# Expert stage: all bias rows of a pair copied into the accumulators by ScalarE, halves joined from the other accumulator

### What does this kernel compute?

```python
gate_scores = softmax(einsum('btd,ed->bte', x, Wg))
topk_val, topk_idx = top_k(gate_scores, 2)
comb = ...                       # normalised shares of the two experts of a token
for e in range(E):               # E = 8
    h = einsum('btd,hd->bth', x, W1[e]) + b1[e]      # 512 wide
    a, b = split(h, 2, axis=-1)
    g = a * sigmoid(b)
    eo = einsum('bth,dh->btd', g, Wo) + bo
    out = out + eo * comb[..., e:e + 1]
```

### Which lines change?

From the eleventh group on, ScalarE copies the bias into ps_a of the odd groups too, so that TensorE has no bias matmul left there. The low half goes to the SBUF tile half, the high half is scaled in place in ps_b, and the join reads ps_b and half. With that ps_a is free after its low half and ps_b after the join. ScalarE's order is new: each low bias is copied right behind a high gate, ahead of the rounding of the next inputs for the even groups.

```diff
--- before.py
+++ after.py
@@ -1792,14 +1792,16 @@
                 if i == 0:
                     pe.wait_ge(s["xT_hi_ready"], k + 1)
                     pe.wait_ge(s["xT_lo_ready"], k + 1)
-                if j >= 2:
-                    pe.wait_ge(s["glu_ready"], j - 1)
-                if j < FIRST_SEED or i == 1:
+                if j < FIRST_SEED:
+                    if j >= 2:
+                        pe.wait_ge(s["glu_a"], j - 1)
                     bias(ps_a[j % 2], low)
                 else:
-                    pe.wait_ge(s["low_seeded"], k - FIRST_SEED // 2 + 1)
+                    pe.wait_ge(s["low_seeded"], j - FIRST_SEED + 1)
                 expert(ps_a[j % 2], low, k, i, s["a_ps"])
                 if j < FIRST_SEED:
+                    if j >= 2:
+                        pe.wait_ge(s["glu_ready"], j - 1)
                     bias(ps_b[j % 2], high)
                 else:
                     pe.wait_ge(s["seeded"], j - FIRST_SEED + 1)
@@ -1857,11 +1859,13 @@
             def low_gate(j):
                 act.wait_ge(s["a_ps"], j + 1)
                 if j >= 2:
-                    act.wait_ge(s["glu_ready"], j - 1)
+                    act.wait_ge(s["glu_a"], j - 1)
                 act.activation(sig[j % 2][:, 0], ps_a[j % 2][:, HE:H2], ACT.Sigmoid).then_inc(s["sig_a_ready"], 1)
 
             def high_gate(j):
                 act.wait_ge(s["b_ps"], j + 1)
+                if j >= 2:
+                    act.wait_ge(s["glu_b"], j - 1)
                 act.activation(sig[j % 2][:, 1], ps_b[j % 2][:, HE:H2], ACT.Sigmoid).then_inc(s["sig_b_ready"], 1)
 
             def load_bias():
@@ -1876,7 +1880,7 @@
                 if j == early_groups:
                     act.wait_ge(s["tables_set"], 1)
                 both = act.value_load(pair_table[0:1, j:j + 1], min_val=0, max_val=(E - 1) * H2 * (PACK + 1))
-                low = (both & (PACK - 1)).with_bounds(min_val=0, max_val=(E - 1) * H2) if j % 2 == 0 else None
+                low = (both & (PACK - 1)).with_bounds(min_val=0, max_val=(E - 1) * H2)
                 return low, (both >> 12).with_bounds(min_val=0, max_val=(E - 1) * H2)
 
             def low_seed(j, low):
@@ -1884,13 +1888,13 @@
                 if FIRST_SEED <= j < GROUPS:
                     if j == FIRST_SEED:
                         act.wait_ge(s["bias_in"], 16 * E)
+                    act.wait_ge(s["glu_a"], j - 1)
+                    act.activation(ps_a[j % 2][:], bias_rows[:, bass.ds(low, H2)], ACT.Copy).then_inc(s["low_seeded"], 1)
+
+            def seed(j, high):
+
+                if FIRST_SEED <= j < GROUPS:
                     act.wait_ge(s["glu_ready"], j - 1)
-                    act.activation(ps_a[j % 2][:], bias_rows[:, bass.ds(low, H2)], ACT.Copy).then_inc(s["low_seeded"], 1)
-
-            def seed(j, high):
-
-                if FIRST_SEED <= j < GROUPS:
-                    act.wait_ge(s["glu_b"], j - 1)
                     act.activation(ps_b[j % 2][:], bias_rows[:, bass.ds(high, H2)], ACT.Copy).then_inc(s["seeded"], 1)
 
             def keep_glu(k):
@@ -1901,24 +1905,27 @@
                 act.activation(gT[k % 2][:, :, 0:n * P], ps_n[:].rearrange("p (h c) -> p h c", h=NH2)[:, :, 0:n * P], ACT.Copy).then_inc(s["gT_ready"], 1)
 
             round_pair(0)
+            experts = {}
             for k in range(PAIRS):
-                low, high = experts_of(2 * k + 1)
                 low_gate(2 * k)
                 if k == 0:
                     load_bias()
-                seed(2 * k + 1, high)
+                    experts[1] = experts_of(1)
+                seed(2 * k + 1, experts[2 * k + 1][1])
+                experts[2 * k + 2] = experts_of(2 * k + 2)
                 high_gate(2 * k)
+                low_seed(2 * k + 2, experts[2 * k + 2][0])
                 if k + 1 < PAIRS:
                     round_pair(k + 1)
                 if k >= 1:
                     keep_glu(k - 1)
-                low, high = experts_of(2 * k + 2)
                 if members(k) == 2:
                     low_gate(2 * k + 1)
-                low_seed(2 * k + 2, low)
+                seed(2 * k + 2, experts[2 * k + 2][1])
+                experts[2 * k + 3] = experts_of(2 * k + 3)
                 if members(k) == 2:
                     high_gate(2 * k + 1)
-                seed(2 * k + 2, high)
+                low_seed(2 * k + 3, experts[2 * k + 3][0])
             keep_glu(PAIRS - 1)
 
         @block.gpsimd
@@ -1956,14 +1963,14 @@
 
             def low_half(j):
                 dve.wait_ge(s["sig_a_ready"], j + 1)
-                dve.scalar_tensor_tensor(out=ps_a[j % 2][:, 0:HE], in0=ps_a[j % 2][:, 0:HE], scalar=share_of(j, LOW), in1=sig[j % 2][:, 0],
+                if j >= 2:
+                    dve.wait_ge(s["glu_ready"], j - 1)
+                dve.scalar_tensor_tensor(out=half[j % 2][:], in0=ps_a[j % 2][:, 0:HE], scalar=share_of(j, LOW), in1=sig[j % 2][:, 0],
                                          op0=ALU.mult, op1=ALU.mult).then_inc(s["glu_a"], 1)
 
             def high_half(j):
                 dve.wait_ge(s["sig_b_ready"], j + 1)
-                if j >= 2:
-                    dve.wait_ge(s["glu_ready"], j - 1)
-                dve.scalar_tensor_tensor(out=half[j % 2][:], in0=ps_b[j % 2][:, 0:HE], scalar=share_of(j, HIGH), in1=sig[j % 2][:, 1],
+                dve.scalar_tensor_tensor(out=ps_b[j % 2][:, 0:HE], in0=ps_b[j % 2][:, 0:HE], scalar=share_of(j, HIGH), in1=sig[j % 2][:, 1],
                                          op0=ALU.mult, op1=ALU.mult).then_inc(s["glu_b"], 1)
 
             def join(j):
@@ -1972,7 +1979,7 @@
                 dve.wait_ge(s["glu_b"], j + 1)
                 if k >= 2:
                     dve.wait_ge(s["gT_ps"], k - 1)
-                dve.tensor_tensor(glu[k % 2][:, j % 2, :], ps_a[j % 2][:, 0:HE], half[j % 2][:], ALU.add).then_inc(s["glu_ready"], 1)
+                dve.tensor_tensor(glu[k % 2][:, j % 2, :], ps_b[j % 2][:, 0:HE], half[j % 2][:], ALU.add).then_inc(s["glu_ready"], 1)
 
             def bias(k, i):
                 j = 2 * k + i
```

More of the change, by code:

```diff
@@ L1892, in seed @@
                 if FIRST_SEED <= j < GROUPS:
-                    act.wait_ge(s["glu_b"], j - 1)
+                    act.wait_ge(s["glu_ready"], j - 1)
                     act.activation(ps_b[j % 2][:], bias_rows[:, bass.ds(high, H2)], ACT.Copy).then_inc(s["seeded"], 1)
```

### What does the profiler show before the change?

How to read it: one execution, slowest core, us unless ns; L and a number is a source line. 1 busy time by engine, 2 the same in 40 slices (tenths; PEclk the granted TensorE clock), 3 DMA queues, 4 the chain that set the end, 5 groups by cost and what they waited for, 6 DMA issues and landing times. The chain is left out here.

```text
span 748.3 us, 14362 instructions
## 1 busy us (share of the span) xinstructions
PE 633.3 (85%) x3583; PEld 493.6 (66%) x3583; DVE 623.1 (83%) x1408; ACT 529.2 (71%) x1289; POOL 535.6 (72%) x623
## 2 busy tenths in 40 slices
PE   3566979999999798989898797726699999999995
PEld 1333667777777575767666575604588888888884
DVE  5389999999999999997999845762588888888884
ACT  2566578989999866978766566821368887877883
POOL 5466667888898767799968875567366666666666
PEclk9999899999999999999999998858799999999998
DMA  3989888999998886798787578768245435444530
GB/s 113 243 137 136 109 129 119 130 150 137 156 141 140 133 120 88 145 169 144 161 138 132 133 190 226 189 180 270 51 83 82 84 65 91 81 81 81 84 67 1
DMA packets 106053, 95.61 MB, mean 128 GB/s; under 512 B 16379, under 2 KB 84566, under 8 KB 105846
## 3 DMA queue, kind: packets, MB, share of 16 engines
q1 hardware_dynamic: 87446, 77.62, 57.5%
q0 software_dynamic: 16176, 12.75, 9.7%
q10 hardware_dynamic: 2352, 4.33, 1.8%
HBM read 36.13 MB, written 25.61 MB: 83 GB/s over the span
## 5 line engine op out<-in xcount | busy, mean ns | idle before, releaser
L1929 POOL DMA_INDIRECT out<-res,index x91 | 141.3, 1553 | 79.3 <-DVE res L1999 62.5
L781 POOL TENSOR_TENSOR rs_prod<-rT,state_rows 128x512 f32<-128x512 f32 x128 | 138.9, 1092 | 47.3 <-DVE state_rows L1407 45.7
L1402 DVE TENSOR_TENSOR kv<-key,v_spread 128x512 f32<-128x512 f32 x128 | 85.0, 675 | 8.8 <-DMA v_spread<-vT 7.2
L1407 DVE TENSOR_TENSOR_SCAN state_rows<-decay,state_rows,kv 128x512 f32<-128x512 f32 x64 | 80.1, 1274 | 0.2
L1407 DVE TENSOR_TENSOR_SCAN state_rows<-decay,kv 128x512 f32<-128x512 f32 x64 | 76.2, 1212 | 0.2
L1861 ACT ACTIVATE sig<-ps_a 128x256 f32<-128x256 f32 x91 | 35.0, 384 | 56.0 <-issue 19.5
L1185 PEld LDWEIGHTS ps_k<-w,gel 128*128 128x128 f32 x512 | 61.3, 200 | 13.3 <-issue 11.2
L1966 DVE SCALAR_TENSOR_TENSOR half<-ps_b,xg,sig 128x256 f32<-128x256 f32 x91 | 43.7, 480 | 26.9 <-ACT sig L1865 25.2
L1185 PE MATMUL ps_k<-w,gel 128*128 128x128 f32 x512 | 64.3, 286 | 1.2 <-ACT gel L1023 1.2
L1959 DVE SCALAR_TENSOR_TENSOR ps_a<-ps_a,xg,sig 128x256 f32<-128x256 f32 x91 | 44.4, 488 | 20.6 <-issue 13.8
L1167 PE MATMUL ps_f<-hnT_hi,mix_hi 128*128 128x512 f32 x128 | 56.3, 440 | 6.1 <-DVE hnT_lo L1530 6.1
(11 more groups left out here) (322 smaller groups left out, 1988.9 us busy)
## 6 DMA issues: line engine op xcount, KB each, us to landing
v_spread<-vT SPq DMA_DIRECT2D x128, 256.0 KB
xg<-sorted_scratch SPq DMA_DIRECT2D x91, 130.0 KB
xin<-in_L_attn_x SPq DMA_DIRECT2D x16, 256.0 KB, 6.6
x<-in_L_attn_x SPq DMA_DIRECT2D x16, 256.0 KB, 5.3
out<-x SPq DMA_DIRECT2D x16, 256.0 KB
sorted_scratch<-gel SPq DMA_DIRECT2D x4, 910.0 KB, 8.6
tokens_scratch<-h SPq DMA_DIRECT2D x12, 256.0 KB
stage<-tokens_scratch SPq DMA_DIRECT2D x16, 128.0 KB, 4.8
```

Source lines behind the costliest of these rows:

```text
L781: pool.tensor_tensor(rs_prod[:, p, idx % 4], rT[p][:], state[idx][:, p * NT:(p + 1) * NT], ALU.mult).then_inc(s["rs_ready"], 1)
L1402: dve.tensor_tensor(kv[idx % 2][:], key[:], v_spread[idx % SPREADS][:], ALU.mult).then_inc(s["kv_ready"], 1)
L1407: dve.tensor_tensor_scan(state[idx][:, 1 + p * NT:1 + (p + 1) * NT], decay[:], kv[idx % 2][:], first, ALU.mult, ALU.add) \
L1929: pool.indirect_dma_start(out_rows, bass.IndirectOffsetOnAxis(ap=index[k % RESULTS][:, i:i + 1], axis=0), res[k % RESULTS][:, i, :], None, ...
```

### What were the times without the change?

| what | value |
|---|---|
| time, median of 3 runs | 751.96 us |
| the profiled execution's own time | 751.08 us |
| its span in the profile | 748.3 us |
| expert stage | about 530 to 748 us of the span |
| busy in 650 to 680 us | PE 30.00, DVE 24.77, ACT 24.09, POOL 20.09 of 30.00 us |
| granted TensorE clock in 560 to 710 us | 1.00 of full speed |
| busy over the whole span | PE 85%, DVE 83%, ACT 71%, POOL 72% |

### What was expected?

A VectorE and ScalarE ring of 4.63 us per pair, besides TensorE, was taken to bind; growing by 0.83 us to 5.46 (or about 0.49), over 41 pairs 20 to 34 us, 29 taken: likeliest 781 us, range 767 to 793.

### Faster or slower?

New time over old: 1.0468, so slower.

The changed kernel takes 786.71 us (median of 10 runs, 785.29 to 789.51) against 751.46 us of the kernel before (10 runs): 35 us more, ratio 1.0468, 95% interval 1.0446 to 1.0489. The profiled execution took 787.21 us, its span is 785.4 us (748.3 before).

What follows compares the result with a forecast made beforehand.

Steps and rivals of the forecast that it cites:

- the ring: Expert stage: VectorE and ScalarE work from even low half through join, bias copy, sigmoid to next low half; 4.63 us, no slack.
- the saved bias matmul: TensorE, one per pair from the sixth pair: 40 x 0.32 = 13 us, if TensorE alone set the pace.
- How the ring grows: Low half to join: low bias copy, then rounding and remainder come before the join; 1.11 us becomes 1.94 us.
- The size: Ring growth over 41 pairs: 20 to 34 us, 29 taken; likeliest time 781 us.
- the lower case: If the 0.19 us between join's end and bias copy was no release delay, the ring grows about 0.49 us.
- the rest stays: Ring after the join: the join still releases a bias copy, now the high one, ahead of the odd high gate; unchanged.
- TensorE idle for some 0.8 us per pair: TensorE in the expert stage: idles some 0.8 us per pair, so its saved matmul is worth nothing.
- The way to the other side: Early low accumulator release shifts ScalarE and VectorE phase; TensorE's 4.63 - 0.32 us sets pace, about 740 us; faster 0.09.
- One more copy on ScalarE: ScalarE gets one more 128x512 copy per pair, a 0.54 us slot; its slots' sum stays below the pair's 4.63 us.

### Why was the prediction right, and which term was too small?

The words used: two groups of rows, even and odd, make a pair of groups; for each group VectorE scales a low half and a high half and adds them in the join; the remainder (xT_lo) is what the rounding of the next pair's inputs (xT_hi, on ScalarE) leaves; a slot is the distance from one start to the next.

The main cause: ScalarE's queue now holds the low bias copy of the next even group ahead of the rounding of the next inputs, and that copy waits for the even low half of VectorE. This lengthens a ring of ScalarE and VectorE work that closes once per pair of groups and had no slack before: it grew from 4.63 to 5.54 us, and 41 x 0.91 = 37 us is the difference of the spans, 748.3 and 785.4 us. Moving this one copy behind the rounding (and behind the copy of the transposed glu, whose place alone changed nothing), with all work kept, brought the pair to 4.71 us and the time to 753.09 us, against 786.71 us with it ahead and about 751 us before the change.

- **That the ring and not only TensorE set the pace before: right, and stronger than said.** The prediction held that both were tight, and that the saved bias matmul would be worth up to 13 us if TensorE alone counted. With these matmuls left out of the kernel before and nothing put in their place, it took 748.41 us, ratio 0.9984 (0.9953 to 1.0014), the pair unchanged at 4.62 to 4.63 us. Two parts of the step are weaker than they read. That the ring had no slack was taken from its length being that of the pair, which holds for any closed round of starts; what bears it out is that its copy starts 0.19 us behind the join's end and its odd high half 0.03 us behind the sigmoid's, and that it kept its length without these matmuls. And a matmul was priced at its slot of 0.32 us, while its successor grows from 0.24 to 0.31 us once it has gone, which makes it 0.25 us. The 30.00 of 30 us busy that TensorE showed came from durations of 0.39 to 0.49 us on slots of 0.23 to 0.33 us: its records overlap and cover small gaps. The Trainium skill, in Perfetto Trace Analysis, section Identifying the Most-Contended Engine, says that TensorE's headroom is to be judged by the share of its peak FLOPs that a kernel reaches or by the busy share of its weight loads, and not by the matmuls' occupancy. The trace agrees: weight loads were busy for 25.86 of the same 30 us.
- **How the ring grows: right link by link.** The way from the even low half to the join was forecast as 0.67 + 0.54 + 0.40 + 0.33 = 1.94 us and measured 0.67 + 0.53 + 0.40 + 0.34 = 1.94 us, against 1.11 us before. A queue that runs strictly in order is what makes the late release of one copy delay the rounding behind it; the Trainium skill states this in PSUM — Partial Sum Buffer, section Engine vs sequencer instructions, and the idle time of 0.4 us in front of the copy, ended by the low half, together with 0.73 us in front of the remainder, ended by the rounding, shows it.
- **The size: too small.** The prediction took 29 us, between 20 us (growth 0.49 per pair) and 34 us (0.83), and came to 781 us; measured were 786.71 us and 0.91 per pair. Two terms were off. First, the lower case assumed that the 0.19 us between join's end and the bias copy was no delay of a release. It is one: in the changed kernel, where ScalarE stood idle in front of both, the high bias copy starts 0.17 us after the join's end (693.32 and 693.49) and the low bias copy 0.20 us after the low half's end (691.44 and 691.64). The 0.49 us of that case do not follow from its terms either: 0.83 less 0.19 is 0.64 us, or 26 us over 41 pairs. Second, "the rest stays" left out that ScalarE's load of the next expert number had moved into the ring, between the bias copy and the sigmoid, where the slot went from 0.54 to 0.63 us. With the load moved out, the slot was 0.54 us, the pair 5.43 us and the time 782.47 us.
- **TensorE idle for some 0.8 us per pair: too small, and without effect on the time.** The figure is the growth of the ring alone and leaves out that TensorE also has a matmul less. Three slots of TensorE are longer than before, by 0.56, 0.19 and 0.34 us, about 1.1 us per pair. The recorded wait is 0.40 us of it, in front of the projection, for the copy of the transposed glu. This is a follower: with that copy put first the wait went and the kernel took 786.93 us, with the same pair of 5.54 us.
- **The way to the other side, that earlier releases let the queues fall into another phase with TensorE setting the pace at about 740 us: did not come about.** It also rested on TensorE alone being 0.32 us shorter than the pair, of which the removal showed 0.25 us. The earlier release of the low accumulator has no use as long as the copy stands in the ring; even with the copy out of the ring the pair was 4.71 us, above the 4.63 us of before.
- **One more copy on ScalarE: no cause.** With the copy given back to TensorE as a matmul and the new order kept, the kernel took 786.09 us with the same pair of 5.54 us.

What stays open: whether the kernel with both the copy behind the rounding and the early load would fall below the kernel before. Both were run singly, the two together were not.

### What carries over to other kernels?

When several engines each run their queue in program order, look for a ring that closes once per iteration and in which every start follows the end that releases it without slack. That its links add up to the iteration time is no sign, since those of any closed round do; leave out a piece of work, or move one, and see whether the iteration changes. Where such a ring binds, work taken off an engine outside it gains nothing, however busy that engine looks. Before an instruction is moved up a queue, ask what it waits for and what stands behind it; here a copy whose result was used only 2.5 us after its start cost about 33 us because work needed at once stood behind it. A register load in a queue belongs off the ring, if there is such a place; moving one gave 0.11 us per pair here.

### What was not expected of the hardware?

The load of a number from SBUF into ScalarE's registers with its decoding took 281 + 152 + 18 = 451 ns, a good part of the 0.54 us slot of a 128x512 copy, and lengthened the slot that it stood in by 0.1 us. The bias copies, the starts on ScalarE that waited for VectorE here, followed the end of the releasing instruction by 0.17 to 0.20 us, while starts on VectorE that waited for ScalarE followed within 0.04 us (sigmoid 693.01 + 0.37 in the kernel before, high half at 693.41). The two bias copies have 0.08 to 0.09 us of register operations of their own for the address; whether these make the difference was not tried.
